# Selective-scan block with a feed-forward behind it: the first half of each chunk is normalised beside the second half's scan

### What does this kernel compute?

```python
def _L0_attn_ref(x, ...):
    xn = x * rsqrt(mean(x * x) + 1e-06) * norm_w
    xn = xn * sigmoid((xn @ select_proj_w.T + select_proj_b) * select_gate)
    xp = xn @ x_proj_w.T                      # delta, B, C: 128 columns each
    delta = softplus(delta @ dt_proj_w.T + dt_proj_b)
    A = -exp(A_log)
    def step(h, inp):                         # 1024 positions, h: 2 x 512 x 128
        dt, bt, ct, xt = inp
        h = exp(dt[:, :, None] * A) * h + (dt * xt)[:, :, None] * bt[:, None, :]
        return h, einsum('bdn,bn->bd', h, ct)
    return (y + x * D_param) @ out_proj_w.T
x = layernorm(x + attn(x))
x = layernorm(x + (silu(x @ w_gate.T) * (x @ w_up.T)) @ w_down.T)   # hidden size 2048
```

### What does the change do?

For each chunk but the last, the stages from the skip term to the first layer norm of the first half (64 positions) are taken out of the thread behind the chunk and put into a thread of their own, which starts at slot 132 of the same chunk. The thread behind the chunk keeps these stages for the second half only. For that `ymodT` gets a buffer of its own instead of a part of `gated`, `v` gets three buffers instead of two, and the ring of states has 7 places instead of 8. The last layer of products (down) is spaced by 3 slots where it was 2 and 3 in turn. The choice of the updates that are scaled ahead by ScalarE is altered.

```diff
-H_RING = 8
+H_RING = 7
+V_RING = 3
+def stages_to_norm(x, w):
+    both, wide = x < LAST, int(x < LAST - 1)
+    yield from [("xd", w, 0), ("ya", w, 0), ("yt", w, 2 + wide), ("ymc", w, 2)]
+    if x == UNITS - 1:
+        for j in range(TILES_IN_A - TILES_IN_A // A_RING, TILES_IN_A):
+            yield "tile", j, 0
+    yield from [("outp", 2 * w, 3), ("outp", 2 * w + 1, 3 + wide), ("ln1", w, 2 * w if both else 4)]
 def stages_behind(x):
...
-    for w in ws:
-        yield from [("xd", w, 0), ("ya", w, 0)] if w == ws[0] else [("xd*", w, 0), ("ya*", w, 0)]
-    for w in ws:
-        yield from [("yt", w, 2 + wide), ("ymc", w, 2)]
...
-        yield from [("outp", 2 * w, 3), ("outp", 2 * w + 1, 3 + wide), ("ln1", w, 2 * w if both else 4)]
+    yield from stages_to_norm(x, ws[-1])
     for w in ws:
         yield from [("vt", w, 3), ("vtc", w, 2)]
...
-            yield "down", 4 * m + q, (2 + q % 2 * wide if both else 1)
+            yield "down", 4 * m + q, (2 + wide if both else 1)
...
-    if c == LAST:
-        threads.append([2 * SLOTS * GP + 4, LAST, list(stages_behind(LAST))])
+    half_way = list(stages_to_norm(c, 0)) if c < LAST else list(stages_behind(LAST)) if c == LAST else []
+    if half_way:
+        threads.append([2 * SLOTS * GP + 4, c, half_way])
...
+        ymod = sb("ymod", [P, D])
-        v_all = sb("v", [P, 2, D])
+        v_all = sb("v", [P, V_RING, D])
-        ymodT_all = gated_all[:, 0:KB, :, :].rearrange("p (w b) x t -> p w (b x t)", w=2)
...
+        def has_piece(t):
+            return any(stage in PIECES for stage, _ in at_steps(t - 1, 2))
+        def wanted(t):
+            yield from ((t, b) for b in range(BATCH) if (t, b) not in on_pool)
+            if not has_piece(t + 1):
+                yield from ((t + 1, b) for b in range(BATCH))
-            place for t in even if t < LAST * TB and light(t) and light(t - 2)
-            for place in ((t + Z_AHEAD, 1), (t + Z_AHEAD + 1, 0), (t + Z_AHEAD + 1, 1)))}
+            place for t in even if t < LAST * TB and light(t) and light(t - 2) for place in wanted(t + Z_AHEAD))}
...
-                    for w in halves(c if c < LAST else LAST + 1):
-                        x_window(c if c < LAST else LAST + 1, w)
+                    x_window(c if c < LAST else LAST + 1, 1)
+                if t % TB == GP and c < LAST:
+                    x_window(c, 0)
...
-                    elif x and j == halves(x)[0]:
-                        e.wait_ge(s_down, 4 * KB * min(x, LAST))
+                    elif window_of(x, j):
+                        e.wait_ge(s_outp, window_of(x, j))
+                        e.wait_ge(s_ln, 6 * (norms["ln1", (window_of(x, j) - 1) // 2, (window_of(x, j) - 1) % 2] + 1))
```

More of the change, by code:

```diff
@@ L110, in stages_behind @@
             yield "tile", j, 0
-    for w in ws:
-        yield from [("xd", w, 0), ("ya", w, 0)] if w == ws[0] else [("xd*", w, 0), ("ya*", w, 0)]
-    for w in ws:
-        yield from [("yt", w, 2 + wide), ("ymc", w, 2)]
-        if x == UNITS - 1:
-            for j in range(TILES_IN_A - TILES_IN_A // A_RING, TILES_IN_A):
-                yield "tile", j, 0
-        yield from [("outp", 2 * w, 3), ("outp", 2 * w + 1, 3 + wide), ("ln1", w, 2 * w if both else 4)]
+    yield from stages_to_norm(x, ws[-1])
     for w in ws:
@@ L260, in v, with squares @@
         def v(x, w):
-            return flat_U[:, D:] if x == LAST else v_all[:, w, :]
+            return flat_U[:, D:] if x == LAST else v_all[:, (2 * x + w) % V_RING if x < LAST else V_RING - 1, :]
         def ymodT(x, w):
-            return w_dt[:, :] if x == LAST else ymodT_all[:, w, :]
-        def squares(x):
+            return w_dt[:, :] if x == LAST else ymod[:, :]
+        def squares(stage, x):
             if x == LAST:
                 return pre[:, :, :].rearrange("p k t -> p (k t)")
+            if stage == "ln1":
+                return ymod[:, :]
             return gated_all[:, KB:KB + 2, :, :].rearrange("p b w t -> p (b w t)")
@@ L375, in build @@
         even = range(FIRST_Z, SEQ - Z_AHEAD, 2)
-        on_pool = {(t + 2, 0): i for i, t in enumerate(
-            t for t in even if not any(stage in PIECES for stage, _ in at_steps(t, 2)))}
+        def has_piece(t):
[4 more added lines that the diff above has]
+                yield from ((t + 1, b) for b in range(BATCH))
+        on_pool = {(t + 2, 0): i for i, t in enumerate(t for t in even if not has_piece(t + 1))}
         on_act = {place: i for i, place in enumerate(
-            place for t in even if t < LAST * TB and light(t) and light(t - 2)
-            for place in ((t + Z_AHEAD, 1), (t + Z_AHEAD + 1, 0), (t + Z_AHEAD + 1, 1)))}
+            place for t in even if t < LAST * TB and light(t) and light(t - 2) for place in wanted(t + Z_AHEAD))}
         for c in range(CHUNKS + 1):
@@ L502, in piece_behind @@
                 e.wait_ge(d_xt[j], 16 * (min(x, LAST) + 1))
-                if x and x != LAST:
-                    e.wait_ge(d_out[j], 16 * min(x, LAST))
+                if x > LAST:
+                    e.wait_ge(d_out[j], 16 * LAST)
+                elif x < LAST and 2 * x + j >= V_RING:
+                    gone = 2 * x + j - V_RING
+                    e.wait_ge(d_out[gone % 2], 16 * (gone // 2 + 1))
                 e.tensor_tensor(v(x, j), x_tok(x, j), d_skip[:, :], ALU.mult).then_inc(s_xd, 1)
@@ L530, in final_window @@
             if stage == "ymc":
+                e.wait_ge(s_ln, 6 * (norms["ln1", LAST - 1, 1] + 1))
                 for i in range(2):
@@ L853, in first_chunk, with layer_norm @@
                         e.activation(u_bc[:, t, b * D:(b + 1) * D], u_first(b), ACT.Copy).then_inc(s_ucp, 1)
-            def layer_norm(src, turn, x, w, n):
+            def layer_norm(stage, src, turn, x, w, n):
                 rows = v(x, w)
@@ L863, in layer_norm @@
                 e.wait_ge(s_ln, 6 * n + 2)
-                e.activation(squares(x), rows, ACT.Square, accum_out=stat[:, 2:3]).then_inc(s_ln, 1)
+                e.activation(squares(stage, x), rows, ACT.Square, accum_out=stat[:, 2:3]).then_inc(s_ln, 1)
                 log_table()
@@ L927, in behind @@
                         e.wait_ge(s_dt, 2 * CHUNKS)
-                    layer_norm(bank("outp", x, j), emptied("outp", x, j), x, j, norms[stage, x, j])
+                    layer_norm(stage, bank("outp", x, j), emptied("outp", x, j), x, j, norms[stage, x, j])
                 elif stage == "vtc":
@@ L955, in behind @@
                     e.wait_ge(s_back, window_of(x, j) + 1)
-                    layer_norm(bank("back", x, j), emptied("back", x, j), x, j, norms[stage, x, j])
+                    layer_norm(stage, bank("back", x, j), emptied("back", x, j), x, j, norms[stage, x, j])
                     e.wait_ge(s_ln, 6 * (norms[stage, x, j] + 1))
```

### What did one profiled run look like?

The page is one execution under the profiler, slowest core; times in us unless marked ns, Lnnn a source line. Parts: engine busy times, 40 slices in busy tenths (PEclk is TensorE's granted clock), DMA queues, the critical chain, the costliest instruction groups (busy, mean ns, idle before and its releaser), DMA issues.

```text
span 2674.4 us, 48843 instructions
## 1 busy us (share of the span) xinstructions
PE 2294.0 (86%) x17036; PEld 1284.7 (48%) x17036; DVE 2581.5 (97%) x4160; ACT 1846.2 (69%) x2463; POOL 1031.0 (39%) x1031
## 2 busy tenths in 40 slices
PE   7866677998789987899779997799967998899998
PEld 4322234554345543555435553455534554465567
DVE  6999999999999999999999999999999999999892
ACT  5678767668676686867867678666767667754653
POOL 2343343443434434344334444344333443344330
PEclk8999999999899999999889999999989999999899
DMA  5666666787667876678757787677765777688694
GB/s 181 212 213 227 226 238 215 275 280 271 239 210 273 278 269 235 238 276 290 263 206 251 274 298 246 213 269 274 280 241 200 275 280 270 243 289 312 228 343 152
DMA packets 192064, 672.20 MB, mean 251 GB/s; under 512 B 20944, under 2 KB 26064, under 8 KB 191824
## 3 DMA queue, kind: packets, MB, share of 16 engines
q1 hardware_dynamic: 152432, 544.02, 57.7%
q10 hardware_dynamic: 39392, 125.06, 13.6%
HBM read 660.61 MB, written 8.39 MB: 250 GB/s over the span
## 4 chain that ended last, share of the span: by engine, by line
PE 42%; DVE 20%; issue 17%; ACT 15%; POOL 4%; DMA 2%; ACTq 0%; DVEq 0%; POOLq 0%
PE banks L1036 15%; PE banks L1200 10%; DVE h L709 8%; PE banks L1276 7%; DVE banks L686 7%; ACT a L981 6%; PE banks L1176 5%; DVE h L706 4%; POOL dexp L581 3%; ACT u_bc L1000 2%; DMA u_bc<-u_scratch 2%; ACT L720 1%; POOL u_bc L593 1%; PE banks L1128 1%; PE banks L1124 1%
## 5 line engine op out<-in xcount | busy, mean ns | idle before, releaser
L686 DVE TENSOR_TENSOR banks<-a,h 128x512 f32<-128x512 f32 x2048 | 1346.0, 703 | 7.2 <-ACT a L981 7.2
L981 ACT ACTIVATE a<-banks 128x2048 f32<-128x2048 f32 x512 | 960.5, 1876 | 481.6 <-PE banks L1200 438.2
L709 DVE SCALAR_TENSOR_TENSOR h<-u_bc,BCt,banks 128x512 f32<-128x512 f32 x1248 | 878.0, 739 | 0.0
L581 POOL TENSOR_TENSOR dexp<-spread,dt 128x512 f32<-128x512 f32 x512 | 540.2, 1055 | 811.7 <-DVE banks L686 754.0
L1200 PE MATMUL banks<-dexp,A 32*128 32x256 f32 x8192 | 625.2, 421 | 162.1 <-ACT a L981 161.1
L1276 PE MATMUL banks<-h,cz 128*32 128x512 f32 x4096 | 639.3, 632 | 86.9 <-DVE h L706 63.5
L1200 PEld LDWEIGHTS banks<-dexp,A 32*128 32x128 f32 x8192 | 390.0, 194 | 497.2 <-ACT a L981 359.2
L706 DVE TENSOR_TENSOR h<-u_bc,banks 128x512 f32<-128x512 f32 x800 | 520.1, 686 | 14.0 <-ACT u_bc L1000 9.6
L1036 PE MATMUL banks<-vT,w_ring 128*128 128x256 f32 x1792 | 457.6, 399 | 6.9 <-ACT up L948 6.2
L1036 PEld LDWEIGHTS banks<-vT,w_ring 128*128 128x128 f32 x1792 | 328.6, 193 | 181.7 <-issue 122.6
L1000 ACT ACTIVATE u_bc<-u_bc,BCt 128x512 f32<-128x512 f32 x534 | 356.7, 713 | 51.2 <-DMA u_bc<-u_scratch 48.4
(11 more groups left out here) (177 smaller groups left out, 1279.8 us busy)
## 6 DMA issues: line engine op xcount, KB each, us to landing
u_bc<-u_scratch SPq DMA_DIRECT2D x1021, 512.0 KB, 4.6
w_ring<-in_gu_w ACTq DMA_DIRECT2D x112, 512.0 KB, 5.3
w_ring<-in_down_w ACTq DMA_DIRECT2D x56, 512.0 KB, 5.6
a<-in_gu_w ACTq DMA_DIRECT2D x16, 512.0 KB, 6.5
a<-in_down_w ACTq DMA_DIRECT2D x8, 512.0 KB, 4.4
x_tok<-in_x_rows SPq DMA_DIRECT2D x15, 256.0 KB, 6.0
out_rows<-v ACTq DMA_DIRECT2D x15, 256.0 KB, 3.9
U<-in_xT ACTq DMA_DIRECT2D x7, 512.0 KB, 6.7
```

The costliest lines, as they stand in the source:

```text
L581: e.tensor_tensor(dexp[:, q % E_RING, :, :, :], spread[:, :].unsqueeze(1).unsqueeze(1).to_broadcast(shape), by_step[:, :, first:first + BS ...
L686: e.tensor_tensor(m_ps[:, b, :], a[:, blk % A_RING, b, s, :], h[:, (t - 1) % H_RING, b * D:(b + 1) * D], ALU.mult).then_inc(s_m, 1)
L709: e.scalar_tensor_tensor(h[:, t % H_RING, part], u_bc[:, t % U_RING, part], BCt[c % 2][:, 0, b * TB + tl:b * TB + tl + 1], m_ps[:, b, :], ...
L981: e.activation(dst.rearrange("p b t (x j) -> p x (b t) j", j=GP), src.rearrange("p g (i r j) -> p (g i) r j", i=PAIR, j=GP), ACT.Exp, scal ...
```

### How fast was the old version?

| | us |
|---|---|
| median of 3 runs | 2671.17 (2668.54 to 2671.43) |
| profiled execution, its own time | 2676.2 |
| span of its trace | 2674.4 |
| VectorE busy | 2581.5 (97%) |
| TensorE matmul busy | 2294.0 (86%) |
| ScalarE busy | 1846.2 (69%) |
| GpSimd busy | 1031.0 (39%) |

### What happened to the run time?

The edit hardly moved the run time (-0.26%).

| | before | changed |
|---|---|---|
| median of 20 runs each, us | 2674.26 (2668.54 to 2683.69) | 2668.32 (2663.15 to 2676.43) |
| ratio, 95% interval | | 0.9974 (0.9964 to 0.9984) |
| span of the profiled execution, us | 2674.4 | 2662.4 |
| input terms scaled ahead, of 2048 | 800 | 763 |
| mean granted clock of TensorE | 0.951 | 0.968 |

The change takes 5.9 us off the median, 0.22%; the ratio of the two kernels' times, 0.9974, says 0.26%, and its interval lies clear of 1. One execution varies by up to 15 us in either kernel, so the 12 us between the two traces is not the gain; the traces say where time went, the medians how much.

The account below looks back on a forecast made before the run. The scan on VectorE was taken to set the end, busy 2581.5 of 2674.4 us. From 2671.2 us, 7.5 of regained stalls left 2663.7, said as 2664, with scaled-ahead updates, start and tail unchanged; 8 in 10 between 2654 and 2675.

Parts of the forecast that it names:

- A position costs 2.53 us with L709 and 2.40 with L706.: VectorE's scan: 2.53 us per position multiplying input terms by B, 2.40 when scaled ahead; about 0.06 us per update.
- Of 12.3 us of stalls at the start of chunk 6 and in chunk 7, 7.5 come back.: VectorE idles 5.05 us around chunk 6's start and 7.22 in chunk 7; separating the meetings regains an estimated 7.5.
- The number of terms scaled ahead stays equal.: Updates scaled ahead, 800 of 2048: light positions lost before the feed-forward and won elsewhere count as equal, no time change.
- The shorter state ring still leaves several positions.: Ring of states: the shorter ring was said to leave several positions still; no time was set for it.
- the scaled terms fall away and the stalls merely move: Scan: 112 of 800 scaled updates lost, 6.7 us, stalls only move, giving 2678 us; slower by over 0.2% had 0.17.
- The feed-forward ends less than 17 positions sooner.: Feed-forward overlaps more of the preparation, but both use one bank, so its end comes less than 17 positions sooner.

### Why was the prediction right, and where it was not?

The forecast was 2664 us, 7.2 below the time known then; measured were 2668.32 us, 5.9 below the kernel before timed beside it. Direction and size held, and 2668.32 lay in the range of 2654 to 2675. That the size came so near is partly luck. In the traces the waits of the first seven chunks gave back 9.2 us, where only the 5.05 us of chunk 6 had been seen; against that stood 5.1 us more waiting in the last chunk, which had been counted on to shrink, and 2.2 us for input terms no longer scaled ahead, which had been put at nothing.

**The main cause.** The move of the first half's stages out of the start of the following chunk made the kernel faster: with the move alone, and the spacing of the down products and the choice of scaled terms as before, the ratio was 0.9980 (0.9963 to 0.9996); with everything but the move it was 1.0067 (1.0042 to 1.0091). What it removed is seen in the traces: VectorE had waited 9.6 us in chunks 0 to 6 for input terms that ScalarE scales ahead, nearly all at positions 20 and 34, each behind one of the thread's two layer norms at 12 and 26. The chain of ScalarE and TensorE was late there as a whole: with the terms at 20 and 34 left to the scan, most of the waits (7.9 us) came back, mainly at position 36, and the ratio was 1.0007 (0.9992 to 1.0021). In the three other kernels with the move and early gate and up products those waits are zero, and in the changed kernel 0.4 us is left, for TensorE.

**"A position costs 2.53 us with L709 and 2.40 with L706."** Right: the medians over the scan are 2.521 and 2.400 in both traces.

**"Of 12.3 us of stalls at the start of chunk 6 and in chunk 7, 7.5 come back."** The first part was right and too small: the 5.05 us at chunk 6 went to zero, and chunks 2 and 4 had the same stalls. The second part, that the meeting in the last chunk would be eased, failed. VectorE's waits there rose from 7.2 to 12.3 us. The meeting of the two threads stayed, 3.6 us for the decay factor and 3.3 us for GpSimd: chunk 6's thread now ends at position 81.5 of the timetable and not at 89, but the last chunk's own starts at 66 as before. And a new stall came. ScalarE's queue and TensorE in the changed kernel:

```profile
2431.21 0.33 ACTq L938 DMA_DIRECT2D w_xp<-in_gu_w  x1
2431.64 0.39 ACTq L938 DMA_DIRECT2D dt<-in_gu_w  x1
2432.07 0.62 ACTq L938 DMA_DIRECT2D t_both<-in_gu_w  x1
2433.10 0.51 ACTq L938 DMA_DIRECT2D w_ring<-in_down_w  x1
...
2446.83 3.75 PE L1199 MATMUL banks<-gated,w_ring 128*128 128x256 f32 x8 [6.85 <-DMA w_ring<-in_down_w]
...
2455.60 1.41 DVE L731 SCALAR_TENSOR_TENSOR h<-u_bc,BCt,banks 128x512 f32<-128x512 f32 x2 [4.79 <-PE banks L1299]
```

```profile
2442.00:2446.00 4.00, 0.00 (x0) 0.00 (x0) 4.00 (x8) 0.00 (x0) 1.11 (x2) 0.53 1.04 423
```

Chunk 6's feed-forward now runs 5.5 positions earlier in chunk 7 but the three 512 KB tiles of the last unit are still issued at position 66. The next down tile now follows them by 1.0 us, where it followed by 3.9 before. The tile took 13.7 us from its issue to the product that waited for it, with the DMA engines full at 423 GB/s; before it took 10.5 us, and TensorE waited 3.54 us, but VectorE did not. In the changed kernel TensorE stood still for 6.85 us, its granted clock fell to 1.2 GHz (0.53 in the 4 us shown), and it came so late to the y products that the ring of states was full. This stall of 2.2 to 4.8 us is in the trace of all five other kernels with the move, and neither in that of the kernel before nor, at this place, in that of the kernel before with seven states; with everything but the move it is 0.35 us. The Trainium skill, SBUF — State Buffer, section "SBUF: two separate sides", gives about 436 GB/s as the peak of this path; the 423 measured here lie just below it.

**"The number of terms scaled ahead stays equal."** Failed: 763 instead of 800, 2.2 us back into the scan. But counting them was not enough. With the old choice put back into the changed kernel, 782 terms were scaled ahead, and the ratio was 0.9991 (0.9978 to 1.0003) against 0.9974 (0.9964 to 0.9984): no gain, though the intervals touch. That kernel had 14.5 us of decay products stretched over 0.9 us in chunks 0 to 6, against 8.1. This kind of time was in a row that the prediction did not read: the decay product of the kernel before (L686), at a mean of 703 ns where its median is 692.

**"The shorter state ring still leaves several positions."** True of steady running, not of the last chunk: with seven states alone, waits of 4.9 us for the y products appeared, against 0.2. The timing of that kernel, 1.0008 (0.9991 to 1.0025), does not show a cost.

**The rival, "the scaled terms fall away and the stalls merely move".** A part of it happened: 37 of the 800 terms fell away, not 112, and in the last chunk the waits grew by 5.1 us. In the first seven the stalls did not move, they went.

**"The feed-forward ends less than 17 positions sooner."** In chunks 1 to 5 it did not end sooner at all: the timetable has the last of its sixteen gate and up steps at position 90.5 in both kernels, and the end of the thread at 126, where it was 123. The gate and up products do begin sooner, but few of them. First activations of the feed-forward in chunk 3 (which starts at 987.1 us) of the changed kernel:

```profile
1065.34 0.38 ACT L969 ACTIVATE sg<-banks 128x256 f32<-128x256 f32 x1
1072.99 0.39 ACT L969 ACTIVATE sg<-banks 128x256 f32<-128x256 f32 x1
...
1105.39 0.38 ACT L969 ACTIVATE sg<-banks 128x256 f32<-128x256 f32 x1
1111.64 0.38 ACT L969 ACTIVATE sg<-banks 128x256 f32<-128x256 f32 x1
```

The first lies 78 us behind the chunk's start, against 117 us before (995.2 to 1112.24). Then the next chunk's preparation takes the one bank, and the third comes at 118 us, where the first used to be: two of sixteen are early, and make room for the stages put into the middle. That room seems to matter: with the move kept but the gate and up products begun at their old place, and the down products two slots apart, the waits for ScalarE were zero, and yet the ratio was 1.0025 (1.0009 to 1.0041). The stretched decay products had risen in exchange, to 15.1 us from 2.8 with the move alone. So taking the waits away is not enough by itself; the gain stays only where the rest of the chunk does not lose as much.

**What stays open.** How much of the median each kind of loss makes up: the traces are single executions. Whether a ring of eight states would have covered the new stall in the last chunk: no run has the move with eight. Whether the slow clock of TensorE makes the stalls or follows them: the fastest kernel had a lower mean clock than the changed one (0.959, 0.968). Whether the even spacing of the down products costs anything: without it the ratio was 0.9963 (0.9947 to 0.9979), and the intervals overlap.

### What carries over to other kernels?

In a kernel bound by one engine's chain, divide the chain's length by its steps and look at each step that is longer: that finds stretched instructions, which no list of waits shows. When a thread is moved in a static timetable, check what kept a half step of distance from what, and in which order two threads put loads into one queue. Leaving out the operation that is waited for is a cheap test of whether it is late by itself or its engine is.

### What did the runs show of the hardware that was not expected?

A decay product (two SBUF inputs, 0.69 us) took up to 1.76 us in the kernel before, 1.78 at most, when a GpSimd instruction ran into it; in all ten traces no decay product took over 0.9 us without one. In the kernel with half a position (1.2 us) less between ScalarE's activation and GpSimd's product such stretching came to 70.6 us in chunks 0 to 6, against 2.8 with the move alone and 15.1 with the distance put back; that kernel, whose thread also ended later, was 2.7% slower than the one before. A load of 512 KB from ScalarE's queue, usually down in 5.3 us, took 13.7 us until its first use behind three others.
